# Routed token rows: fetched by each tile through inverted places, in place of a scatter into expert order

## The edit

Nothing is written to `sorted` any more, and the scratch and its fill are gone. In the front part VectorE makes, for each of 56 columns of places (7 chunks of 8), a one-hot row of the lane and one of the tile; TensorE multiplies them and sums all in one bank, which gives for each slot the token that belongs there. VectorE decodes that into two lists, from_row and to_row. In the routed part GpSimd fetches each tile's rows from h_rows by an indirect DMA, six tiles ahead. Tiles are no longer scaled; VectorE applies the gate weight when it adds y_rows to the accumulators in the third part, where GpSimd added before.

```diff
-            sp.wait_ge(sb["zeroed"], 2)
-            sp.wait_ge(sb["fill_ok"], 1)
-            empty = sb["fill"][:].unsqueeze(1).to_broadcast([P, SLOT_TILES, ROW])
-            sp.dma_start(io["sorted"].rearrange("(t p) d -> p t d", p=P), empty).then_inc(slots_filled, 16)
...
-            for g in range(BEFORE):
+            for g in range(GROUPS):
                 sp.dma_start(acc[:, 4 * g:4 * g + 4, :], by_group(io["x2_rows"], g)).then_inc(acc_landed[g > 1], 16)
...
-            sp.wait_ge(w_lo, 6)
-            for u in range(RB):
-                load_rows(u)
-            for g in range(BEFORE, GROUPS):
-                sp.dma_start(acc[:, 4 * g:4 * g + 4, :], by_group(io["x2_rows"], g)).then_inc(acc_landed[1], 16)
...
-            for u in range(RB, 2 * GROUPS):
-                sp.wait_ge(rows_sent[u % RB], 64 * (u // RB))
-                load_rows(u)
...
-            for u in range(2 * GROUPS):
-                b = u % RB
-                pool.wait_ge(rows_landed[b], 32 * (u // RB) + 32)
-                nc.gpsimd.tensor_copy(rows[:, b, :, :, D:ROW], meta[:, 2 * u:2 * u + 2, :, :]).then_inc(meta_set, 1)
-                pool.wait_ge(meta_set, u + 1)
-                for t in range(2):
-                    for k in range(TOPK):
-                        at = slot[:, 2 * u + t, k:k + 1]
-                        nc.gpsimd.indirect_dma_start(io["sorted"], bass.IndirectOffsetOnAxis(ap=at, axis=0),
-                                                     rows[:, b, t, k, :], None).then_inc(rows_sent[b], 16)
...
+            def place_rows(c):
+                pe.wait_ge(hot_ok, 3 * c + 3)
+                for m in range(CHUNK):
+                    last = nc.tensor.matmul(PLACE_BANK[:, 0:2 * SLOT_TILES], lane_hot[:, c % 2, m, :],
+                                            tile_hot[:, c % 2, m, :, :].rearrange("p n t -> p (n t)"),
+                                            start=c == 0 and m == 0, stop=c == CHUNKS - 1 and m == CHUNK - 1,
+                                            skip_group_check=True)
+                last.then_inc(hot_used, 1)
...
+                for c in CHUNKS_IN.get(i - 1, ()):
+                    place_rows(c)
...
+            def make_hot(c):
+                b, cols = c % 2, slice(CHUNK * c, CHUNK * c + CHUNK)
+
+                def each(t, n):
+                    return t[:, cols].unsqueeze(2).to_broadcast([P, CHUNK, n])
+
+                def up_to(n):
+                    return count_up[:, 0:n].unsqueeze(1).to_broadcast([P, CHUNK, n])
+
+                if c == 0:
+                    dve.wait_ge(nums_ok, 4)
+                    dve.wait_ge(lanes, 4)
+                if c >= 2:
+                    dve.wait_ge(hot_used, c - 1)
+                if c >= 1:
+                    dve.wait_ge(hot_ok, 3 * c)
+                nc.vector.tensor_tensor(placed[:], up_to(SLOT_TILES), each(tile_no, SLOT_TILES), ALU.is_equal).then_inc(tile_eq, 1)
+                nc.vector.tensor_tensor(lane_hot[:, b, :, :], up_to(P), each(lane_no, P), ALU.is_equal).then_inc(hot_ok, 1)
+                dve.wait_ge(tile_eq, c + 1)
+                for n in range(2):
+                    nc.vector.tensor_tensor(tile_hot[:, b, :, n, :], placed[:], each(place[n], SLOT_TILES), ALU.mult
+                                            ).then_inc(hot_ok, 1)
...
+            def decode():
+                dve.wait_ge(hot_used, CHUNKS)
+                within, block = PLACE_BANK[:, 0:SLOT_TILES], PLACE_BANK[:, SLOT_TILES:2 * SLOT_TILES]
+                nc.vector.tensor_copy(block_f[:], block).then_inc(decoded, 1)
+                dve.wait_ge(decoded, 1)
...
+                dve.wait_ge(decoded, 5)
+                nc.vector.tensor_tensor(from_f[:], from_f[:], to_f[:], ALU.add).then_inc(decoded, 1)
+                nc.vector.tensor_tensor(to_f[:], to_f[:], pad_row[:], ALU.add).then_inc(decoded, 1)
+                dve.wait_ge(decoded, 6)
+                nc.vector.tensor_copy(sb["from_row"][:], from_f[:]).then_inc(rows_of_ok, 1)
+                dve.wait_ge(decoded, 7)
+                nc.vector.tensor_copy(sb["to_row"][:], to_f[:]).then_inc(rows_of_ok, 1)
...
+                for c in CHUNKS_IN.get(i, ()):
+                    make_hot(c)
+                if i - 1 == max(CHUNKS_IN):
+                    decode()
...
         def gpsimd(pool):
-            def take_meta(t):
-                pool.wait_ge(h_landed[t % HB], 16 * (t // HB) + 16)
-                nc.gpsimd.tensor_copy(meta[:, t, :], h_in[:, t % HB, D:ROW]).then_inc(meta_ok, 1)
-
-            for t in range(2):
-                take_meta(t)
+            def fetch(t):
+                if t >= HB:
+                    pool.wait_ge(h_turned, t - HB + 1)
+                at = sb["from_row"][:, t:t + 1]
+                nc.gpsimd.indirect_dma_start(h_in[:, t % HB, :], None, io["h_rows"], bass.IndirectOffsetOnAxis(ap=at, axis=0)
+                                             ).then_inc(h_landed[t % HB], 16)
+
+            pool.wait_ge(sb["sem_rows_of_ok"], 2)
+            for t in range(HB):
+                fetch(t)
             for t in range(SLOT_TILES):
-                if t + 2 < SLOT_TILES:
-                    take_meta(t + 2)
                 pool.wait_ge(y_ready, t + 1)
-                at = meta[:, t, 0:1].bitcast(U32)
+                at = sb["to_row"][:, t:t + 1]
                 nc.gpsimd.indirect_dma_start(io["y_rows"], bass.IndirectOffsetOnAxis(ap=at, axis=0), y[:, t % YB, :], None
                                              ).then_inc(y_sent[t % YB], 16)
+                if t + HB < SLOT_TILES:
+                    fetch(t + HB)
...
-                nc.scalar.activation(y[:, t % YB, :], O_BANK[b][:, 0:D], ACT.Copy, scale=meta[:, t, 1:2]).then_inc(y_half, 1)
+                nc.scalar.copy(y[:, t % YB, :], O_BANK[b][:, 0:D]).then_inc(y_half, 1)
...
-                if 0 <= t - 1 and t - 1 + HB < SLOT_TILES:
-                    act.wait_ge(h_turned, t)
-                    act.wait_ge(meta_ok, t)
-                    load_rows(act, t - 1 + HB)
...
-                nc.vector.scalar_tensor_tensor(out=y[:, t % YB, :], in0=O_BANK[t % 2][:, D:2 * D],
-                                               scalar=meta[:, t, 1:2], in1=y[:, t % YB, :], op0=ALU.mult,
-                                               op1=ALU.add).then_inc(y_ready, 1)
+                nc.vector.tensor_tensor(y[:, t % YB, :], O_BANK[t % 2][:, D:2 * D], y[:, t % YB, :], ALU.add
+                                        ).then_inc(y_ready, 1)
...
+        Y_IN = {1: order[0:3], 2: order[3:5], 3: order[5:7]}
...
-            for n, g in enumerate(order):
-                pool.wait_ge(y_landed[g], 32)
-                whole = acc[:, 4 * g:4 * g + 4, :]
-                for k in range(TOPK):
-                    if k:
-                        pool.wait_ge(y_added, TOPK * n + k)
-                    nc.gpsimd.tensor_tensor(whole, whole, y_all[:, k, 4 * g:4 * g + 4, :], ALU.add).then_inc(y_added, 1)
+            pool.wait_ge(y_added, 4 * TOPK * GROUPS)
...
+            def add_routed(g):
+                dve.wait_ge(y_landed[g], 32)
+                for k in range(TOPK):
+                    for t in range(4 * g, 4 * g + 4):
+                        if k:
+                            dve.wait_ge(y_added, 4 * TOPK * order.index(g) + t - 4 * g + 1)
+                        nc.vector.scalar_tensor_tensor(out=acc[:, t, :], in0=y_all[:, k, t, :],
+                                                       scalar=sb["weight_of"][:, k, t:t + 1], in1=acc[:, t, :],
+                                                       op0=ALU.mult, op1=ALU.add).then_inc(y_added, 1)
...
-            for i in (len(items) - 2, len(items) - 1):
-                accumulate(i)
+                if i + 1 == len(items):
+                    accumulate(i - 1)
+                for n in Y_IN.get(i, ()):
+                    add_routed(n)
+            accumulate(len(items) - 1)
```

More of the change, by code:

```diff
@@ L67, in fuse_weights @@
         tanh_ok, pad_ok = sem("tanh_ok"), sem("pad_ok")
-        bias_in, bias_ok, fill_ok = sem("bias_in"), sem("bias_ok"), sem("fill_ok")
-        sb["zeroed"], sb["fill_ok"] = zeroed, fill_ok
+        bias_in, bias_ok = sem("bias_in"), sem("bias_ok")
         groups = [(4 * i + par, 4 * i + par + 2) for i in range(4) for par in (0, 1)]
@@ L86, in gpsimd @@
                                     base=0, pattern=[[-1, P]], channel_multiplier=1).then_inc(ident_ok, 1)
[L88 to L92, removed]
             for part in ("kvT_hi", "kvT_lo"):
@@ L230, in attend @@
         hrow = buf("hrow", [N, 2, HW_ROW])
-        x_landed, slots_filled = sem("x_landed"), sem("slots_filled")
+        x_landed = sem("x_landed")
         res_landed = [sem(f"res_landed{b}") for b in range(2)]
@@ L836 @@
 SHARED_BUFS = [("ident", [P, P], F32), ("tanh_g", [P, 2], F32), ("bo", [N, D], F32),
[L837 removed]
+               ("kvT_hi", [P, 2, MW], F32R), ("kvT_lo", [P, 2, MW], F32R),
                ("wqk_hi", [P, H, 2 * C], F32R), ("wqk_lo", [P, H, 2 * C], F32R),
```

(125 more changed lines are left out.)

12 lines of the change are left out of this document (2 added, 10 removed).

## The computation

```python
# N = 3584 tokens, D_MODEL = 256, HIDDEN = 512, E_ROUTED = 14, TOP_K = 2
def _ffn(xn, rw, W1, W2):
    ms = jnp.mean(xn * xn, axis=-1, keepdims=True)
    h = xn * jax.lax.rsqrt(ms + RMS_EPS) * rw
    return jax.nn.silu(h @ W1) @ W2
gates = jax.nn.softmax(xf @ router_w, axis=-1)
top_v, top_i = jax.lax.top_k(gates, TOP_K)
masked = jnp.zeros_like(gates).at[jnp.arange(N)[:, None], top_i].set(top_v)
masked = masked / (masked.sum(axis=-1, keepdims=True) + EPS)
routed_out = jnp.einsum('end,ne->nd', routed, masked)    # routed: _ffn of every expert
out = x + jnp.tanh(g_ffn[0]) * (routed_out + shared)     # shared: sum of both shared _ffn
```

## Baseline

| | |
|---|---|
| time, median of 3 runs | 1613.81 us (1612.7 to 1614.38) |
| the profiled execution: its time, its span | 1619.13 us, 1617.4 us |
| TensorE busy | 1509.5 us (93%) |
| VectorE, ScalarE busy | 1126.5 us (70%), 1018.3 us (63%) |
| GpSimd busy | 459.8 us (28%) |
| granted TensorE clock, mean | 0.968 |

### One profiled run, no edit

How to read it: one execution, slowest core, us unless ns; L and a number is a source line. 1 busy time by engine, 2 the same in 40 slices (tenths; PEclk the granted TensorE clock), 3 DMA queues, 4 the chain that set the end, 5 groups by cost and what they waited for, 6 DMA issues and landing times. The chain is left out here.

```text
span 1617.4 us, 34486 instructions
## 1 busy us (share of the span) xinstructions
PE 1509.5 (93%) x10102; PEld 1398.8 (86%) x10102; DVE 1126.5 (70%) x2788; ACT 1018.3 (63%) x2641; POOL 459.8 (28%) x742
## 2 busy tenths in 40 slices
PE   6797999999999999999999999996896689999997
PEld 6697999999999999999999999996684578888887
DVE  5686888788888888888888888884861234444446
ACT  4575777777777777777777777774531235555552
POOL 1003134131241322413314033111047203333338
PEclk9898999999999999999999999998897699999999
DMA  9315302112021121211211202101637435664234
GB/s 266 78 16 40 103 13 97 74 50 97 17 101 66 50 97 39 79 72 44 97 74 44 87 29 97 68 15 52 247 100 215 164 119 180 235 229 134 80 125 192
DMA packets 89921, 160.89 MB, mean 99 GB/s; under 512 B 20688, under 2 KB 73184, under 8 KB 86272
## 3 DMA queue, kind: packets, MB, share of 16 engines
q1 hardware_dynamic: 74784, 135.29, 26.3%
q0 software_dynamic: 6000, 16.45, 2.8%
q10 hardware_dynamic: 9072, 8.33, 1.8%
HBM read 94.06 MB, written 65.98 MB: 99 GB/s over the span
## 5 line engine op out<-in xcount | busy, mean ns | idle before, releaser
L631 ACT ACTIVATE prob<-bank,nmax 112x375 f32<-112x375 f32 x512 | 296.2, 579 | 247.2 <-DVE nmax L720 245.8
L703 DVE TENSOR_TENSOR pT_lo<-bank,pT_hi 125x336 fp32r<-125x336 f32 x512 | 257.0, 502 | 101.8 <-ACT pT_hi L643 99.2
L720 DVE TENSOR_REDUCE nmax<-bank 112x1 f32<-112x375 f32 x512 | 276.4, 540 | 33.7 <-PE bank L499 27.7
L553 PE MATMUL bank<-keep_ident,prob 112*125 112x112 f32 x1536 | 254.4, 274 | 31.1 <-DVE pT_lo L703 30.9
L553 PEld LDWEIGHTS bank<-keep_ident,prob 112*125 112x125 f32 x1536 | 227.0, 189 | 60.3 <-issue 46.2
L643 ACT CAST pT_hi<-bank 125x336 fp32r<-125x336 f32 x512 | 223.4, 436 | 1.3 <-PE bank L553 1.2
L497 PE MATMUL bank<-attend_wvo_hi,zT_hi 128*112 128x256 f32 x512 | 179.2, 350 | 0.6 <-DVE zT_lo L703 0.6
L497 PE MATMUL bank<-attend_kvT_hi,qp_hi 128*112 128x376 f32 x512 | 171.7, 335 | 0.8 <-ACT prob L631 0.7
L498 PE MATMUL bank<-attend_kvT_hi,qp_lo 128*112 128x376 f32 x512 | 171.4, 335 | 0.0
L499 PE MATMUL bank<-attend_kvT_lo,qp_hi 128*112 128x376 f32 x512 | 171.4, 335 | 0.0
L636 ACT ACTIVATE prob<-prob,prob_inv 112x375 f32<-112x375 f32 x256 | 153.4, 599 | 1.6 <-DVE prob_inv L726 0.4
(11 more groups left out here) (226 smaller groups left out, 3809.1 us busy)
## 6 DMA issues: line engine op xcount, KB each, us to landing
w_split<-we_split SPq DMA_DIRECT2D x14, 2048.0 KB, 6.9
keep_weights<-w_split SPq DMA_DIRECT2D x14, 2048.0 KB
we_in<-in_w SPq DMA_DIRECT2D x28, 512.0 KB, 5.9
sorted<-keep_fill SPq DMA_DIRECT2D x1, 8901.0 KB, 35.3
keep_tile_in<-sorted ACTq DMA_DIRECT2D x63, 129.0 KB
keep_rows<-h_rows SPq DMA_DIRECT2D x28, 256.0 KB
over_y_all<-y_rows SPq DMA_DIRECT2D x14, 512.0 KB, 8.9
kv_in<-in_ctx SPq DMA_DIRECT2D x32, 187.5 KB
```

The lines of the kernel that those rows point to most:

```text
L553: last = nc.tensor.transpose(T[s % 2][0:MP, c * N:(c + 1) * N], prob[:, s % NB, c * MP:(c + 1) * MP], ident[0:N, 0:N])
L631: nc.scalar.activation(prob[:, s % NB, :], S[s % 3][0:N, 0:M], ACT.Exp, bias=nmax[:, s % NB:s % NB + 1], accum_out=psum_[:, s % NB:s % NB ...
L703: return nc.vector.tensor_tensor(dst, src, hi.bitcast(F32), ALU.subtract)
L720: nc.vector.tensor_reduce(nmax[:, s % NB:s % NB + 1], S[s % 3][0:N, 0:M], AX, ALU.max, negate=True).then_inc(max_ready, 1)
```

## Forecast, written ahead of the run

TensorE was taken to bound the kernel, starved in one stretch by the scatters. The sum was 1613.8 - 46 + 6.6 + 3 = 1577 us; with a few leftover stalls 1579 us, between 1567 and 1597 us.

## On the chip

The edit saved 2.8% of the run time.

The changed kernel takes 1569.2 us (median of 4 runs, 1566.58 to 1573.0) against 1614.1 us for the kernel before in the same session; the ratio is 0.9719, 95% interval 0.9693 to 0.9746. The profiled execution of the changed kernel took 1573.0 us, its span is 1571.0 us. On the profile's page TensorE is now busy in almost every slice, and the dip of the clock in the front part is gone; one short dip is left in the 29th slice, at the end of attention and in the gates, ahead of the front part's shared products.

The account below looks back on a forecast made before the run.

Parts of the forecast that it names:

- Loss of 46 us in the front part: Front part, where GpSimd issues the scatters: about 46 us of TensorE time lost on the path, most of which should go.
- What starves the engines: Front part: the scatters' small row packets were taken to hold up the instruction supply of TensorE, VectorE and ScalarE.
- The way to a slower kernel: Routed stage: 69 gathers starve engines like the scatters, 0.84 us each, 58 us, giving about 1637 us; chance of slower 0.05.
- One-hot products, 6.6 us: Front part: 56 added TensorE products, each at most as long as the output's, add 6.6 us.
- the bound of 5.1 us: Front part: a chunk's one-hot operands take VectorE at most 5.1 us, mostly hidden beside TensorE work.
- A gather beside the scatter fits: Routed tiles: stay TensorE-bound; GpSimd has 17.33 us of work per 50 us, so a 0.98 us gather fits.
- The fill of the scratch: Scratch's large fill: listed among what the change removes, with no time of its own in the sum.
- The end, +3 us: End: 56 VectorE additions replace GpSimd's 14 and queue ahead of the last shared splits, adding 3 us.
- bounded at 484 ns: End: each of the 56 additions on VectorE takes at most 484 ns, 27 us beside its other work.

## Review

### Why the prediction held, and where its steps missed

The prediction was 1579 us, between 1567 and 1597 us; measured were 1569.2 us. The main cause is the one it named: the 56 scatters of the front part, issued one behind the other, left TensorE standing with nothing to wait for but the issue of its next instruction, and their removal gave back about 47 us. With the scatters alone taken out of the kernel before, it took 1565.06 us, and its front part, from the first shared product to the end of the last output, fell from 163.5 to 115.8 us, with TensorE busy in all of 60 us at a DMA share of 0.57.

**Loss of 46 us in the front part: right.** It came from five hidden products of 5.60 us and six outputs of 5.69 us that could have ended 46 us sooner. In the changed kernel they follow without a gap. The front's shared items take 41.8 us less with the added work, 47.7 us less in the run without scatters and without the added work.

**What starves the engines: right in the agent; the reason given is not shown.** The prediction took the small row packets to hold up the instruction supply. With most of the row loads taken away and the scatters kept, the DMA engines were at 0.23 to 0.28, TensorE was busy for 3 to 4 of 20 us, and the kernel took 1627.26 us. So it is not the volume, and not the loads. For the supply the runs speak less clearly. The profile has a queue q8 that brings instructions. The Trainium skill, page "Runtime: NRT & Kernel Launch", section "Instruction fetch mechanics", says that each sequencer fetches its instructions through its own DMA queue in blocks of 16 KiB; q8's 36 packets of 0.59 MB in the whole execution before, 16.4 KB each, agree in size. No packet of q8 landed in 55 us of starving in the run without most row loads, but that follows from the starving as well: between two packets TensorE ran 271 matmuls and weight loads there (74 us), 281 where it waited for rows in the run with the scatters spaced out (52 us), and 259 to 269 where it was fed (20 us). In the kernel before a packet landed at 1223 us, and TensorE starved on for 50 us. So a missing packet is no sign of the cause, and how the scatters hold up the issue stays open.

**The way to a slower kernel: fell.** The prediction gave every indirect DMA a fixed price of 0.84 us, which would have cost the routed part 58 us for its gathers. With two tiny waited memsets behind every scatter of the kernel before, the scatters came 1.67 us apart instead of 1.36 us, and TensorE was busy in all of 1190 to 1270 us, with the same scatters and loads. The price is one of back-to-back issue. In the routed part of the changed kernel a scatter and a gather come per 3.45 us, with GpSimd waiting between tiles, and nothing starves. Whether it is the distance or the wait that frees the engines was not told apart.

**One-hot products, 6.6 us: right.** They stand on the chain with 1.74 us for each 16, 6.1 us for 56. VectorE's operands took 3.4 us per chunk, under the bound of 5.1 us, and stayed hidden.

**"A gather beside the scatter fits": the step that failed.** It fits GpSimd's time, 28.30 of 50 us, but the step asked only for throughput. A gather was issued behind the wait for a finished tile, about two tiles before its rows were needed, and while an expert's weights loaded it took 6 to 7.5 us to land. The routed part grew from 240.2 to 254.5 us, where the prediction added nothing. With every gather issued two tiles sooner the routed part took 244.2 us and the kernel 1560.02 us. The Trainium skill, page "DMA: Bandwidth & Descriptors", section "Rules for kernel authors", advises to issue a DMA early and wait on its semaphore late; this trace agrees, with 10.3 us for two tiles.

**The fill of the scratch: named, and given no time.** The sum held nothing for it, yet attention ended 17.7 us sooner. In its first 200 us the kernel before had 16.7 us less of TensorE's work done than the changed one. With the fill of 8.9 MB put back alone TensorE was busy for 7.2 us less in the first 100 us, with the store of 8832 row numbers of 4 bytes put back alone for 7.1 us less in the second; some 3 us are not settled.

**The end, +3 us: wrong in sign.** It went by 1.3 us the other way. The 56 additions took 479 ns each, as bounded at 484 ns. The step left out that GpSimd's 14 additions bounded the end before: the chain ran over them from 1572.3 to 1610.4 us, and the change took them off it; now it runs over VectorE. It also left out that VectorE's 16 splits had been slowed beside GpSimd's additions: 1822 ns each on average before, though the five ahead of the first addition took 0.69 us, and 691 ns after, 18 us of VectorE time. The Trainium skill, page "GPSIMD Engine Reference", section "Key points", says that GpSimd shares its SBUF interfaces with VectorE and contends with instructions that have two SBUF inputs; the splits have two, and these numbers agree. No run tells the shares of the two apart.

So the middle of the range was missed by only 10 us although two terms were wrong by more than that: 17.7 us gained in attention and 14.3 us lost in the routed part. That they have opposite signs is luck.

### What to carry to other kernels

Where an engine stops on nothing but issue while GpSimd sends one indirect DMA behind the other, suspect that pace: here it helped to leave the DMAs out (47.7 us in the front part) or to put waited work between them, and moving fewer bytes did not. Do not take an instruction queue without packets for the cause before you have counted what its engine used up. When a plain load becomes an indirect one, compare its time to landing under the heaviest other traffic with the lead it gets, not only its issue time with the issuing engine's slack. Whatever a change removes early in the kernel deserves a look of its own, even if it seems hidden.

### What the runs showed of the hardware

- Indirect DMAs of 128 rows of about 1 KB, issued 1.34 us apart, let TensorE go on at one matmul or weight load per 0.7 us or a multiple of it, at DMA shares down to 0.23, and VectorE and ScalarE at 8 instructions from 1210 to 1270 us. Issued 1.67 us apart with two waited memsets between them, at a DMA share of 0.51 to 0.78, they cost TensorE nothing.
- The starving began some 19 us behind the first scatter (1190.5 to 1209.6 us in the run without the later loads), and ended about 6 us behind the last one (1264.0 to 1270 us). It began while the DMA engines were full (a share of 1.04 from 1208 to 1212 us) and went on at 0.28.
- Between two packets of instruction queue q8 TensorE ran 259 to 281 matmuls and weight loads in the runs with spaced scatters and without the later loads, whether that took 20 or 74 us.
- TensorE's granted clock was 0.50, its lower level of 1.2 GHz, in the windows in which it was busy for 3 to 5 of 20 us; where it had run again without a gap from 1270 us on, the window to 1290 us shows 0.88, and the fed windows of the front part show 1.00.
